# Attention: one of a pair's sixteen row maxima taken by way of ScalarE and GpSimd

**Profiler page.** One profiled execution on the slowest core, in us unless ns is written; L12 is line 12 of the kernel. 1 busy time (PEld: TensorE's weight loads), 2 busy tenths in 40 slices (PEclk: granted clock), 3 DMA queues, 4 the chain that ended last, 5 costly groups with the idle time before them and its releaser, 6 DMA issues. The chain is left out here.

```text
span 1665.5 us, 25522 instructions
## 1 busy us (share of the span) xinstructions
PE 1347.3 (81%) x8474; PEld 661.6 (40%) x8475; DVE 1117.5 (67%) x2072; ACT 823.3 (49%) x1724; POOL 258.2 (16%) x444
## 2 busy tenths in 40 slices
PE   5889926799999999999999978999955668556665
PEld 5557713112222222222222247677744354334535
DVE  5534467899999999999999655444446556214753
ACT  2222215288888888888888833332216122112512
POOL 0524404121012102300000000702430000000000
PEclk9999959699999999999999986999986789658778
DMA  7101121112211111112121009101120000000001
GB/s 226 37 28 48 48 76 21 12 21 26 27 26 25 25 24 25 24 26 27 26 27 17 5 22 279 51 3 32 51 83 1 11 4 7 0 0 2 1 11 51
DMA packets 50910, 60.51 MB, mean 36 GB/s; under 512 B 10929, under 2 KB 39313, under 8 KB 49521
## 3 DMA queue, kind: packets, MB, share of 16 engines
q1 hardware_dynamic: 46400, 50.07, 14.5%
q0 software_dynamic: 4352, 8.99, 1.6%
q10 hardware_dynamic: 48, 0.04, 0.0%
HBM read 32.00 MB, written 16.40 MB: 29 GB/s over the span
## 5 line engine op out<-in xcount | busy, mean ns | idle before, releaser
L1320 DVE TENSOR_REDUCE at_negm<-at_ps_s 128x1 f32<-128x1024 f32 x512 | 606.0, 1221 | 29.4 <-PE at_ps_s L1402 22.5
L1385 ACT ACTIVATE at_pT<-at_ps_p 128x512 f32<-128x512 f32 x1024 | 537.8, 602 | 95.3 <-PE at_ps_p L1415 91.2
L1402 PE MATMUL at_ps_s<-a_KT,a_QT 48*128 48x512 bf16 x1024 | 345.3, 397 | 5.6 <-DVE at_negm L1320 3.0
L1415 PE MATMUL at_ps_p<-a_QT,a_KT 50*128 50x512 bf16 x1024 | 319.7, 385 | 31.0 <-ACT at_pT L1385 25.1
L1436 PE MATMUL at_ps_o<-at_pT,a_vx 128*9 128x512 f32 x2048 | 269.1, 598 | 5.6 <-ACT at_oT L1373 5.6
L1415 PEld LDWEIGHTS at_ps_p<-a_QT,a_KT 50*128 50x128 bf16 x1024 | 76.8, 94 | 357.6 <-ACT at_pT L1385 328.1
L1402 PEld LDWEIGHTS at_ps_s<-a_KT,a_QT 48*128 48x128 bf16 x1024 | 75.2, 94 | 88.9 <-DVE at_negm L1320 70.2
L1289 POOL TENSOR_TENSOR at_mp<-at_negm,g_zero 128x16 bf16<-128x16 f32 x32 | 6.9, 215 | 583.4 <-DVE at_negm L1320 433.9
L2319 DVE RECIPROCAL sc_sq<-sc_sq 128x128 f32<-128x128 f32 (+11 forms) x27 | 20.3, 751 | 74.7 <-ACT sc_sq L2289 74.7
L1436 PEld LDWEIGHTS at_ps_o<-at_pT,a_vx 128*9 128x9 f32 x2048 | 31.4, 88 | 65.1 <-issue 55.4
L841 DVE TENSOR_TENSOR fax_gu<-fax_ps_b,fax_sg 128x352 f32<-128x352 f32 x36 | 18.9, 525 | 52.1 <-ACT fax_sg L817 52.1
(11 more groups left out here) (451 smaller groups left out, 2243.0 us busy)
## 6 DMA issues: line engine op xcount, KB each, us to landing
g_xwgu<-xwgu SPq DMA_DIRECT2D x4, 1536.0 KB, 26.5
Hs<-fill SPq DMA_DIRECT2D x2, 2600.0 KB, 10.5
a_QT<-a_parts SPq DMA_DIRECT2D x64, 48.0 KB
a_KT<-a_parts SPq DMA_DIRECT2D x64, 48.0 KB
g_xwd<-xwd SPq DMA_DIRECT2D x4, 768.0 KB, 29.8
g_w<-w SPq DMA_DIRECT2D x2, 1232.0 KB, 14.8
fax_hs<-Hs SPq DMA_DIRECT2D x18, 130.0 KB
fbx_hs<-Hs SPq DMA_DIRECT2D x18, 130.0 KB, 2.2
```

The source lines that it names most:

```text
L1320: nc.vector.tensor_reduce(out=negm[:, u, at:at + 1], in_=ps_s[:, h, :], axis=AX.X, op=ALU.max, negate=True).then_inc(s_mx, 1)
L1385: nc.scalar.activation(pT[:, (PT_ * i + s) % 3 * 4 + n, :], ps_p[:, k % SLOTS, :], ACT.Exp, scale=SCALE).then_inc(s_e, 1)
L1402: mm = nc.tensor.matmul(ps_s[:, h, half * CW:(half + 1) * CW], QT[r, i % RING, t * P:(t + 1) * P], KT[r, i % RING, half * CW:(half + 1) * ...
L1415: nc.tensor.matmul(ps_p[:, k % SLOTS, :], KT[r, i % RING, s * P:(s + 1) * P], QT[r, i % RING, half * CW:(half + 1) * CW], start=True, stop ...
```

**Old kernel.**

| what | value |
|---|---|
| median of three runs | 1665.95 us (1664.94 to 1667.69) |
| profiled execution, its own time / its span | 1667.6 / 1665.5 us |
| busy over the span: PE, DVE, ACT, POOL | 1347.3, 1117.5, 823.3, 258.2 us |
| row maxima on DVE, first to last start | 302.9 to 936.7 us |
| in 500 to 600 us: PE, DVE, ACT, POOL busy | 94.60, 96.02, 87.15, 17.44 us |
| granted TensorE clock in 500 to 600 us | 1.00 |

**Task.**

```python
q = rms_norm(proj(Wq), qn_w)          # B=4, H=16, N=1024, Dh=8
k = rms_norm(proj(Wk), kn_w)
v = proj(Wv)
scores = jnp.einsum('bhnd,bhmd->bhnm', q, k) * scale
attn = jax.nn.softmax(scores, axis=-1)
out = jnp.einsum('bhnm,bhmd->bhnd', attn, v)
```

**Change tried.** For pairs 1 to 31 the maximum of query tile 4, head 1 goes another way, and for pair 0 those of tiles 0 and 2, head 1: 33 of 512. ScalarE copies the 128 x 1024 scores from PSUM to SBUF, between the exponentials n = 1 and n = 2 of turn 2 of the pair before. GpSimd folds the copy in half three times; each folding is three instructions (lo - hi, its maximum with 0, plus hi), in widths of 512, 256 and 128. VectorE takes the maximum of the remaining 128 columns after the pair's fifteen direct maxima, and `split_max` waits for it. TensorE waits for the ScalarE copy instead of the maximum before it overwrites that PSUM buffer.

```diff
@@ -1192,6 +1192,28 @@
     return 0 if i == 0 else 1 + PAIR_TURNS * (i - 1) + 4 * MAX_AT
+ASIDE_T = 4
+REST = 128
+FOLDS = 9
+ASIDE_S = ASIDE_T - LEAD + 1
+
+
+def aside(i, t, h):
+
+    return h == 1 and (t in (0, 2) if i == 0 else t == ASIDE_T)
+
+
+def asides(i, t, h):
+
+    return sum(1 for j in range(i + 1) for v in range(PT_) for g in range(2)
+               if aside(j, v, g) and (j, v, g) <= (i, t, h))
+
+
+def directs(i, t, h):
+
+    return 2 * PT_ * i + 2 * t + h + 1 - asides(i, t, h)
+
+
 def stage_attention(nc, sems, K, A):
     identb = K["identb"]
@@ -1206,6 +1228,7 @@
         oT = m.sb("oT", [P, 2, CW])
         r1 = m.sb("r1", [P, 256])
         on = m.sb("on", [P, 2, CW])
+        scores = (on.rearrange("p u n -> p (u n)"), m.sb("sc", [P, N])[:, :])
         stats = Stats(m, K)
         ps_s = m.ps("ps_s", [P, 2, N])
         ps_p = m.ps("ps_p", [P, SLOTS, CW])
@@ -1217,6 +1240,9 @@
         s_z = m.sem("s_z")
         s_s = m.sem("s_s")
         s_mx = m.sem("s_mx")
+        s_cp = m.sem("s_cp")
+        s_fd = m.sem("s_fd")
+        s_pm = m.sem("s_pm")
         s_sp = m.sem("s_sp")
         s_p = m.sem("s_p")
         s_e = m.sem("s_e")
@@ -1279,9 +1305,30 @@
         @block.gpsimd
         def _(pool):
+            def folded(i, folds):
+                for t in range(PT_):
+                    if aside(i, t, 1):
+                        n = asides(i, t, 1)
+                        pool.wait_ge(s_cp, n)
+                        w = N // 2
+                        while w >= REST:
+                            x = scores[(n - 1) % 2]
+                            lo, hi = x[:, 0:w], x[:, w:2 * w]
+                            nc.gpsimd.tensor_tensor(out=lo, in0=lo, in1=hi, op=ALU.subtract).then_inc(s_fd, 1)
+                            pool.wait_ge(s_fd, folds + 1)
+                            nc.gpsimd.tensor_scalar(out=lo, in0=lo, scalar1=0.0, scalar2=None,
+                                                    op0=ALU.max).then_inc(s_fd, 1)
+                            pool.wait_ge(s_fd, folds + 2)
+                            nc.gpsimd.tensor_tensor(out=lo, in0=lo, in1=hi, op=ALU.add).then_inc(s_fd, 1)
+                            folds += 3
+                            pool.wait_ge(s_fd, folds)
+                            w //= 2
+                return folds
+
             def split_max(i):
                 u = i % 2
-                pool.wait_ge(s_mx, 16 * (i + 1))
+                pool.wait_ge(s_mx, directs(i, PT_ - 1, 1))
+                pool.wait_ge(s_pm, asides(i, PT_ - 1, 1))
                 if i >= 2:
                     pool.wait_ge(s_p, turn_max(i - 2) + 1)
                 x = negm[:, u].rearrange("p (h t) -> p h t", h=2)
@@ -1290,6 +1337,7 @@
                 pool.wait_ge(s_sp, 2 * i + 1)
                 nc.gpsimd.tensor_tensor(out=o[:, :, 1, :], in0=x, in1=o[:, :, 0, :], op=ALU.subtract).then_inc(s_sp, 1)
+            folds = folded(0, 0)
             split_max(0)
             n = 0
             for i in range(PAIRS):
@@ -1304,6 +1352,7 @@
                         pool_parts(nc, pool, K, A, r1, s_st, n, unit % 2, b + 1, unit // 2 * 256, 256)
                         n += 1
                 if i + 1 < PAIRS:
+                    folds = folded(i + 1, folds)
                     split_max(i + 1)
         @block.vector
@@ -1315,10 +1364,18 @@
                     dve.wait_ge(s_sp, 2 * (i - 1))
                 for t in range(PT_):
                     for h in range(2):
+                        if aside(i, t, h):
+                            continue
                         dve.wait_ge(s_s, 16 * i + 2 * t + h + 1)
                         at = h * PT_ + t
                         nc.vector.tensor_reduce(out=negm[:, u, at:at + 1], in_=ps_s[:, h, :], axis=AX.X, op=ALU.max,
                                                 negate=True).then_inc(s_mx, 1)
+                for t in range(PT_):
+                    if aside(i, t, 1):
+                        n, at = asides(i, t, 1), PT_ + t
+                        dve.wait_ge(s_fd, FOLDS * n)
+                        nc.vector.tensor_reduce(out=negm[:, u, at:at + 1], in_=scores[(n - 1) % 2][:, 0:REST],
+                                                axis=AX.X, op=ALU.max, negate=True).then_inc(s_pm, 1)
             def scaled(c):
                 dve.wait_ge(s_r, c + 1)
@@ -1372,6 +1429,16 @@
                     act.wait_ge(s_oc[u], 128 * (i // 2))
                 nc.scalar.activation(oT[:, u, :], ps_o[:, :], ACT.Copy).then_inc(s_oe, 1)
+            def negated(i, t):
+                n = asides(i, t, 1)
+                act.wait_ge(s_s, 16 * i + 2 * t + 2)
+                if n > 2:
+                    act.wait_ge(s_pm, n - 2)
+                nc.scalar.activation(scores[(n - 1) % 2], ps_s[:, 1, :], ACT.Copy).then_inc(s_cp, 1)
+
+            for t in range(PT_):
+                if aside(0, t, 1):
+                    negated(0, t)
             evac_max(0)
             for i in range(PAIRS):
                 for s in range(PT_):
@@ -1386,6 +1453,8 @@
                                              scale=SCALE).then_inc(s_e, 1)
                         if s == 1 and n == 2 and i:
                             evac_out(i - 1)
+                        if s == ASIDE_S and n == 1 and i + 1 < PAIRS:
+                            negated(i + 1, ASIDE_T)
             evac_out(PAIRS - 1)
             act.wait_ge(s_oe, PAIRS)
             send(act, PAIRS - 1, 1)
@@ -1395,9 +1464,12 @@
             def by_query(i, t, h, half):
                 if t == 0 and h == 0 and half == 0 and i >= RING - 1:
                     pe.wait_ge(s_ld[i % RING], loads(i))
-                n = 16 * i + 2 * t + h
-                if half == 0 and n >= 2:
-                    pe.wait_ge(s_mx, n - 1)
+                if half == 0 and i + t:
+                    j, v = (i, t - 1) if t else (i - 1, PT_ - 1)
+                    if aside(j, v, h):
+                        pe.wait_ge(s_cp, asides(j, v, h))
+                    else:
+                        pe.wait_ge(s_mx, directs(j, v, h))
                 r = slice(h * HR, h * HR + KR)
                 mm = nc.tensor.matmul(ps_s[:, h, half * CW:(half + 1) * CW], QT[r, i % RING, t * P:(t + 1) * P],
                                       KT[r, i % RING, half * CW:(half + 1) * CW], start=True, stop=True)
@@ -1441,7 +1513,8 @@
                 b, u = c // 2, c % 2
                 if j == 0:
                     if c == 0:
-                        pe.wait_ge(s_mx, 16 * PAIRS)
+                        pe.wait_ge(s_mx, directs(PAIRS - 1, PT_ - 1, 1))
+                        pe.wait_ge(s_pm, asides(PAIRS - 1, PT_ - 1, 1))
                     pe.wait_ge(s_rs, b + 1)
                     if c >= 2:
                         pe.wait_ge(s_on, c - 1)
```

**Forecast.** A ScalarE and TensorE cycle of 2.37 us a turn was taken to hold the pace without VectorE. Sum: 1666 + 29 (copy) + 6 (GpSimd waits) - 3 (pair 0) = 1698 us, range 1672 to 1714.

**Outcome.** The edit cost 9.1% of the run time.

The kernel took 1815.59 us (median of four runs, 1814.82 to 1816.84) against 1665.99 us before: a ratio of 1.0905, 95% interval 1.0891 to 1.0919, 150 us more.

What follows compares the result with a forecast made beforehand.

Steps and rivals of the forecast that it cites:

- What holds the pace: In each turn, ScalarE and TensorE hold 2.37 us without VectorE, so less VectorE work gives back nearly nothing.
- The copy: On ScalarE between exponentials n = 1 and n = 2: about 1.06 us long, costing 0.95 us for 31 pairs, +29 us.
- The GpSimd chain: Nine instructions before the transposed maxima: 7.0 us against three and a half turns, 0.2 us wait each, +6 us.
- Pair 0: At the first pair, whose maxima VectorE takes alone: the change gives back 3 us.

Runs made afterwards that it cites:

- two foldings: Against the change, the last of three foldings left out, VectorE's short maximum over 256 columns: 1707.18 us, ratio 1.0249 to the kernel before.

**Why the prediction was wrong.**

Foretold was 1698 us, slower, as it came, but with +32 us where +150 were measured.

**What holds the pace.** A turn is one of a pair's eight key tiles. The prediction held that a cycle of ScalarE's exponential and TensorE's key and value matmuls, 2.37 us, sets the turn without VectorE, although VectorE was 96% busy with maxima of exactly 2 x 1.184 us a turn. What it drew from this was right: with the same 33 maxima cut to 128 columns and nothing else changed, the kernel took 1.0003 times as long as before (95% interval 0.9989 to 1.0017). So relief of VectorE is worth nothing; that the other cycle is what then sets the turn is read from the timeline, and no run shortened it. The Trainium skill, in "Perfetto Trace Analysis", Identifying the Most-Contended Engine, has the engine with the highest occupancy optimized first; among VectorE, ScalarE and GpSimd, for which it goes by occupancy, that was VectorE, and relieving it gave nothing. The measurement decides.

**The copy.** Its duration was put at 1.06 us and was 1.07 us. Its cost was put at 0.95 us a pair and was 1.14 us, in the turn and the one behind it: 35 us instead of 29. The place of the cost was right, the size nearly.

**The GpSimd chain: the step that failed.** The prediction put the chain at 7.0 us against three and a half turns, and so 0.2 us of waiting for a pair, 6 us. Both sides of that margin were off. The nine instructions took 8.43 us: 7.73 us busy (1.27 + 1.48 + 1.27 + 0.72 + 0.84 + 0.73 + 0.45 + 0.52 + 0.45) and 0.7 us between them, each waiting for the one before. The busy time was over 7.0 us for two reasons: the maximum with zero takes 1.48 us for 512 columns where the subtraction takes 1.27 (0.4 us in all), and 128 columns take 0.45 us, not the half of 0.67. The short maximum, the two instructions of the splitting and the handovers, 1.12 us, had been left out. And from the landing of the copy TensorE had not three and a half turns of work left, 8.3 us, but 7.53 us (691.19 to 698.72), as the copy lands only after the third of its turn's four key matmuls is due. So 9.55 us met 7.53 us: 2.02 us of idle TensorE ahead of the transposition of the row maxima, of which there is one for each pair. A wait of 0.31 us for ScalarE that the kernel before has in the same turn fell away, so each such wait made the pair 1.7 us longer, 53 us in 31 pairs. The profile agrees: it books 62.8 us of idle time there, less 31 x 0.31 us.

**The clock, which the prediction did not have at all.** TensorE was granted half its clock for about 3 us behind most of these waits (0.50 from 700.74 to 703.92), 26 of 30. The other four pairs show what it cost. Each row is one pair, from transposition to transposition: start and end, length, TensorE busy and number of its instructions, granted clock, DMA share, GB/s.

```profile
749.84:772.45 22.61, 19.10 (x130) 1.00 0.17 22
772.45:796.39 23.94, 20.18 (x129) 0.93 0.16 21
```

The four pairs at full clock took 22.54 to 22.62 us with the same idle wait, and the mean pair 23.72: 1.14 us, or 35 us in all. Eight needless matmuls in each wait bear this out: the waiting stayed, most pairs ran at full clock and took the same 22.6 us, and the mean pair 22.78 us. And after the last transposition, where no query scores are left to make, the half clock stayed for over 60 us:

```profile
938.00:960.00 22.00, 21.08 (x113) 1.00 0.02 5
```

```profile
1059.00:1080.00 21.00, 20.61 (x66) 0.50 0.00 0
1080.00:1120.00 40.00, 40.00 (x119) 0.50 0.01 2
```

The first fence is the kernel before, the second the one after, from the last transposition on: clock 1.00 against 0.50. From there to the end it took 754.2 us instead of 726.6, 28 us more.

**Pair 0.** 3 us were to come back where VectorE works alone, more than the 2.4 us of its two long maxima. From the first maximum to the first transposition it was 24.5 us before and 24.8 us after: nothing came back. With the maxima cut and nothing else changed it was 24.5 us as well, so VectorE's time there was not worth anything either.

The sum: 35 us for the copy, 53 us of waiting, 35 us of half clock in the pairs, 28 us at the end, less 4 us by which the stages ahead of the attention happened to be shorter: 147 us of the span's 148. The waiting is what the pair's 3.99 us leave beside the copy and the clock, so that this sum had to come out; what checks it is the idle time in the profile, 53 us.

What makes the clock fall, and what decides whether it stays down to the end, is open. No pair of the kernel before or of the one with the earlier detour had a fall, and the half clock came mostly behind waits of 2 us; but with the late chain alone, waits of about 2.3 us brought it in 19 of 30 cases, and with filled waits it fell 7 times behind eight matmuls and 0.3 to 0.7 us of idleness. A kernel with the copy but without the foldings, and the one with the filled waits, took 754.7 and 751.8 us from the last transposition on in their profiled executions, although their pairs ran at a granted clock of 0.97 to 1.00.

The main cause is the lateness of the GpSimd chain, with the half clock that follows. With all operations unchanged and the detour begun one turn earlier (query tile 3 instead of 4), the kernel took 1687.82 us, 128 us less than the change. With the late chain alone, no ScalarE copy and all maxima on VectorE, it took 1777.7 us, 112 us more than before. Of the 22 us left to the early detour 20 are the copy, 0.64 us a pair: work was added to ScalarE, in whose cycle there was no room for it, to relieve an engine whose relief is worth nothing.

**What to carry to other kernels.**

A busy share of 96% is no proof of a bound: follow one turn's cycle from release to release and see which engines are in it, or shorten the busy engine's work alone and time it. When work moves to a slower engine, add up its whole chain, with each handover and the steps behind it, against the time until its result is due; if it comes late, begin it earlier before anything else. Where TensorE runs without a gap, count a wait of 2 us at its own length and, as an estimate from these two kernels, at another 0.8 to 1.1 us for the half clock behind it.

**What the hardware showed unexpectedly.**

- GpSimd's two-operand subtraction was faster than its one-operand maximum with a constant: 1.271 against 1.485 us for 128 x 512 f32, 0.726 against 0.843 for 256 columns, 0.454 against 0.523 for 128 (500 to 700 us of the kernel after). The Trainium skill, in "GPSIMD Engine Reference", section 3.1, measures about 2.6 cycles an element for a two-operand addition at 1.2 GHz; the rows agree, (1271 - 454) / 384 = 2.13 ns, an estimate of 2.55 cycles. The one-operand form goes at (1485 - 523) / 384 = 2.51 ns.
- Idle stretches of TensorE of 2.0 to 2.3 us ahead of the transposition were followed by half clock within 2 us of resumed work in 26 of 30 pairs of the change and 19 of 30 with the late chain alone. Where the idle stretches were 0.93 us (the copy) and about 0.5 us (two foldings), one pair of 31 had a fall; where they were 0.93 us (the copy) and about 0.8 us (copy, no foldings), two of 31 and the last.
- The half clock can last: over 60 us at 0.50 behind the last transposition, with TensorE 98 to 100% busy, where the kernel before has 1.00.
- Eight extra matmuls of no use, in an idle wait, shortened the mean pair from 23.72 to 22.78 us, by 4%.
